# Layer 2's rows copied from SBUF to SBUF, one transfer a row, instead of through device memory

### What does this kernel compute?

```python
x = x + L0(gn(x)); x = x + L1(gn(x))
# layer 2: a filter of 3 x 3 taps, of its own for every point, made from a small image of x
x = x + _dyn_conv(gn(x), wt, 3)        # out += xp[:, :, dh:dh+h, dw:dw+w] * wt[:, :, dh*3+dw]
# layer 3: Hartley transforms over rows and columns of each channel
cos_part = dht2(v); sin_part = dht2(flip(v)); phase = arctan2(sin_part, cos_part)   # v = gn(x)
x = x + idht2(out_dht) * cos(phase)    # out_dht: the low modes of cos_part, mixed by the weights
```

### What does the change do?

The batches and the memory `x3` go. For every tile, once it is added, SyncE issues one transfer for each of its eight rows (four rows, two halves): it reads 512 bytes of that row from each of 64 partitions of `T` and writes the 32 KB into the one partition of `XY` where layer 3 wants the row. That is 128 transfers in all; the wait at the end is for all of them.

```diff
-    SENT = (0, 4, 8, 12, 14, 15, NT)
-    NQ = len(SENT) - 1
...
-            def rows(q, h):
-                return slice(HR * h + TR * SENT[q], HR * h + TR * SENT[q + 1])
-
-            def back(q):
-
-                sp.wait_ge(x3_stored[q], 32)
-                for h in range(2):
-                    sp.dma_start(XY[rows(q, h)], x3[rows(q, h)]).then_inc(rows_loaded, 16)
-
-            for q in range(NQ):
-
-                sp.wait_ge(acc_ev, SENT[q + 1])
-                for h in range(2):
-                    sp.dma_start(x3[rows(q, h)].rearrange("y c x -> c y x"), T[64 * h:64 * h + 64, rows(q, 0)]
-                                 ).then_inc(x3_stored[q], 16)
-                if q:
-                    back(q - 1)
-            back(NQ - 1)
-            sp.wait_ge(rows_loaded, 32 * NQ)
+            for n in range(NT):
+
+                sp.wait_ge(acc_ev, n + 1)
+                for r in range(TR * n, TR * n + TR):
+                    for h in range(2):
+                        sp.dma_start(XY[HR * h + r:HR * h + r + 1, :, :], T[64 * h:64 * h + 64, r, :]).then_inc(rows_loaded, 16)
+            sp.wait_ge(rows_loaded, 16 * W)
             sp.wait_ge(ahead_loaded, 16 * len(ahead))
...
-    x3 = scratch("x3_dram", (B, W, C, W))
```

More of the change, by code:

```diff
@@ L1433, in _, with layer2_apply @@
                 v.tensor_copy(YE[0:C, (S2 + 1) * h, :], half[:, 1 + (R2 - 1) * h, 1:1 + S2]).then_inc(edges_ready, 1)
-def layer2_apply(nc, R, WP, image, ahead, gn3, x3):
+def layer2_apply(nc, R, WP, image, ahead, gn3):
     NAP = S2 + 1
@@ L1468, in layer2_apply @@
         P = ctx.enter_context(nc.psum_tensor("d_P", [128, 8, 512], F32))
-        x3_stored = [sem("x3_stored%d" % q) for q in range(NQ)]
         rows_loaded = sem("rows_loaded")
@@ L1702, in _, with layer2 @@
             v.tensor_copy(gn3[:, :, :], P[:, 7, 128:128 + 2 * C].rearrange("p (s c) -> p s c", s=2)).then_inc(rows_ready, 1)
-def layer2(nc, R, BS, norm, WP, ident, gsum, ahead, gn3, x3, k):
+def layer2(nc, R, BS, norm, WP, ident, gsum, ahead, gn3, k):
     with ExitStack() as ctx:
@@ L1713, in layer2 @@
         layer2_small(nc, R, BS, norm, WP, image, k)
-        layer2_apply(nc, R, WP, image, ahead, gn3, x3)
+        layer2_apply(nc, R, WP, image, ahead, gn3)
 NM = 16
@@ L2124, in program @@
     B = x.shape[0]
-    def scratch(name, shape):
-        return nc.dram_tensor(name, shape, F32, kind="Internal").ap()
-    x3 = scratch("x3_dram", (B, W, C, W))
     stored = nc.alloc_semaphore(name="out_stored")
@@ L2150, in program @@
         ahead += [(WP[:, CHP * n:CHP * n + CHP], k["w_pairs"][:, CHP * n:CHP * n + CHP]) for n in range(NCH - 1)]
-        layer2(nc, R, BS, norm, WP, ident, gsum, ahead, gn3, x3[0], k)
+        layer2(nc, R, BS, norm, WP, ident, gsum, ahead, gn3, k)
         layer3(nc, R, (WP, cas2, casup, csum, cinv1, ident), gn3, out[0], k, stored)
```

### What did one profiled run look like?

One profiled execution on the slowest core, in us unless ns is written; L12 is line 12 of the kernel. 1 busy time (PEld: TensorE's weight loads), 2 busy tenths in 40 slices (PEclk: granted clock), 3 DMA queues, 4 the chain that ended last, 5 costly groups with the idle time before them and its releaser, 6 DMA issues. The chain is left out here.

```text
span 1080.8 us, 12862 instructions; the slowest of 8 cores (1073.2 to 1080.8 us)
## 1 busy us (share of the span) xinstructions
PE 891.5 (82%) x4698; PEld 678.7 (63%) x4698; DVE 727.5 (67%) x1043; ACT 357.0 (33%) x542; POOL 370.9 (34%) x258
## 2 busy tenths in 40 slices
PE   0567898999667999999999984876699962989995
PEld 0455697999625888877888862334144422879992
DVE  3799969786248488799886435114899961798206
ACT  3378749473075341222211110002611110763000
POOL 0000000000000007777778309001887841894005
PEclk9989999899878999999999996999999985998557
DMA  8000000000431000000000009002402593000005
GB/s 173 0 1 1 1 2 1 1 1 1 106 80 42 0 1 1 1 1 1 1 1 1 1 1 153 1 1 80 169 1 52 95 142 122 2 1 2 1 1 156
DMA packets 40271, 37.68 MB, mean 35 GB/s; under 512 B 20529, under 2 KB 38161, under 8 KB 38450
## 3 DMA queue, kind: packets, MB, share of 16 engines
q1 hardware_dynamic: 38434, 36.39, 15.4%
q10 hardware_dynamic: 1776, 0.47, 0.3%
HBM read 28.46 MB, written 8.39 MB: 34 GB/s over the span
## 5 line engine op out<-in xcount | busy, mean ns | idle before, releaser
L1056 POOL TENSOR_TENSOR lines<-lines,b_PROD 128x1024 f32<-128x1024 f32 x64 | 156.7, 2448 | 121.9 <-DVE b_PROD L1157 115.5
L221 DVE TENSOR_TENSOR a_D<-a_iota,a_COORD 128x1024 f32<-128x1024 f32 x96 | 116.7, 1217 | 20.7 <-PE a_P L389 20.7
L314 ACT ACTIVATE a_D<-a_D 128x1024 f32<-128x1024 f32 x96 | 105.3, 1097 | 52.8 <-DVE a_D L221 52.5
L389 PE MATMUL a_P<-a_D 128*128 128x128 f32 x768 | 100.1, 283 | 25.1 <-DVE a_D L539 22.3
L389 PEld LDWEIGHTS a_P<-a_D 128*128 128x128 f32 x768 | 92.8, 194 | 39.8 <-DVE a_D L539 33.5
L1050 POOL MEMSET lines<- 128x1152 f32 x2 | 2.1, 1057 | 324.6 <-POOLq L58 324.6
L1157 DVE SCALAR_TENSOR_TENSOR b_PROD<-b_P,b_b3m,b_Y 128x1024 f32<-128x1024 f32 x64 | 81.8, 1281 | 29.3 <-PE b_P L1034 29.1
L940 PE MATMUL b_P<-b_G,b_W0P 128*128 128x512 f32 x288 | 91.5, 404 | 6.1 <-ACT b_W0P L845 6.1
L1667 DVE TENSOR_TENSOR WP<-d_P,g_G 128x512 f32<-128x512 f32 x144 | 90.6, 684 | 4.3 <-PE d_P L1591 3.5
L406 PE MATMUL a_P<-lines,a_XT 128*128 128x128 f32 x768 | 89.3, 280 | 4.5 <-ACT lines L320 3.1
L406 PEld LDWEIGHTS a_P<-lines,a_XT 128*128 128x128 f32 x768 | 88.8, 197 | 5.6 <-issue 5.6
(11 more groups left out here) (320 smaller groups left out, 1509.5 us busy)
## 6 DMA issues: line engine op xcount, KB each, us to landing
WP<-in_w_pairs_dram SPq DMA_DIRECT2D x4, 2080.0 KB, 13.5
a_D<-in_x_dram SPq DMA_DIRECT2D x8, 512.0 KB, 12.6
lines<-in_x_dram SPq DMA_DIRECT2D x8, 512.0 KB, 14.1
out_dram<-lines SPq DMA_DIRECT2D x4, 1024.0 KB, 5.4
WP<-in_blocks_dram SPq DMA_DIRECT2D x12, 288.0 KB, 6.8
x_dram<-lines SPq DMA_DIRECT2D x6, 512.0 KB, 5.5
lines<-x_dram SPq DMA_DIRECT2D x6, 512.0 KB
a_XT<-in_interp_dram SPq DMA_DIRECT2D x1, 768.0 KB, 6.6
```

The costliest lines, as they stand in the source:

```text
L221: return nc.vector.tensor_tensor(D[:, g % UN], bc(iota[:, :].unsqueeze(1).unsqueeze(1), [128, 2, GR, 128]), bc(COORD[:, :, at:at + GR].uns ...
L314: nc.scalar.activation(flat(g), flat(g), ACT.Abs).then_inc(abs_ready, 1)
L389: mm = nc.tensor.matmul(P[:, ROWS[g % 4], 128 * r:128 * r + 128], D[:, g % UN, 0, r, :], D[:, g % UN, 1, r, :], start=True, stop=True)
L1056: nc.gpsimd.tensor_tensor(pair(T, p), pair(T, p), PROD[:, (p * ADDS + t - 1) % NS], ALU.add).then_inc(added, 1)
```

### How long did it take before?

| | us |
|---|---|
| median of 3 runs | 1083.86 (1080.0 to 1093.38) |
| profiled execution | 1082.72 |
| its span, slowest core (all cores 1073.2 to 1080.8) | 1080.8 |
| PE busy | 891.5 (82%) |
| VectorE busy | 727.5 (67%) |
| GpSimd busy | 370.9 (34%) |
| DMA, mean of the span | 35 GB/s |

### What happened to the run time?

Run time went down by 1.0%.

| | before | changed |
|---|---|---|
| median, us | 1084.41 (1080.0 to 1093.38) | 1072.5 (1069.91 to 1107.88) |
| ratio | | 0.9899, 95% interval 0.9869 to 0.9929 |
| profiled execution, us | 1082.72 | 1072.5 |
| its span, slowest core | 1080.8 | 1070.4 |
| memory read / written, MB | 28.46 / 8.39 | 24.27 / 4.19 |

The memory traffic fell by 4.19 MB each way: 128 rows of 32 KB that are no longer stored and loaded.

The account below looks back on a forecast made before the run. Transfers alone were taken to bound the end of layer 2: from 882.0, 5.2 us of issues and about 3 us of landing put layer 3 near 892 instead of 908, 15 us less. Predicted 1069 us, range 1063 to 1121.

Parts of the forecast that it names:

- The transfers alone set the end of layer 2: End of layer 2: engines wait about 21 us for the last store, the loads behind it and the barrier.
- Two rows are written at once when the halves take turns: Row transfers into XY: two rows written at once, near 0.7 us a row; 0.78 allowed without a backlog.
- The loads of before took 1.26 us a row: Last eight loaded rows before the change: 10.1 us after issue, 26 GB/s, limited by few partitions or few DMA engines.
- The rival, rows written one after the other: Row transfers at 1.2 us each: 128 rows last 154 us, to 945, kernel 1121 us; slower by over 2%: chance 0.36.
- Issuing is what the pace hangs on: SyncE's queue: 0.65 us an issue, eight issues 5.2 us, just inside the 6.2 us between tiles.
- the sum: End of layer 2: behind 882.0 come 5.2 us of issues and about 3 us for the last landing; layer 3 near 892.
- Layer 3 starts about 10 us behind the last tile's signal: End of layer 2: last store issued at 882.0, layer 3 starting near 892 instead of 908.
- The last landing: End of layer 2: the last row transfer lands about 3 us behind the issues, an estimate.
- 15 us less in all: Whole kernel: layer 3 starting near 892 instead of 908 was counted as 15 us less, giving 1069 us.

### Why was the prediction right?

The outcome in one sentence: the change took the store, the wait for it and the loads of whole rows out of the end of layer 2, so that layer 3 starts 11.5 us behind the last tile instead of 24 to 28, and the kernel takes 1072.5 instead of 1084.4 us (ratio 0.990, interval 0.987 to 0.993).

- **The transfers alone set the end of layer 2.** Right. On core 5 the copy that completes the factors of the normalisation started 21.8 us before layer 3 (886.25 and 908.01), and starts 6.5 us ahead of it now (884.44 and 890.93); VectorE waited for the barrier for 21.5 us and now for 6.2.

- **Two rows are written at once when the halves take turns, near 0.7 us a row, so the queue keeps up.** Right, and this decided between a gain and a loss. With the same 128 transfers in another order, four rows of one half and then four of the other, DMA ran at 30 GB/s with all engines taken, 1.1 us a row, and layer 3 began 48 to 57 us behind the last tile; the kernel took 1116 us. In the changed order the rate is 53 GB/s while the queue issues. So four neighbouring partitions set a limit even with all 16 engines at work. Reading from one half is not that limit: the stores of before read 95 GB/s from each half at the same time. The Trainium skill, page "SBUF — State Buffer", section "Door 1: The DMA port swizzle", says that four neighbouring partitions share a port, for which it gives 27.6 GB/s, and that 64 further on is another port. The 30 GB/s here are close to that, 9% above. The same page of the Trainium skill says in its section "Can I just issue two DMAs to hit both halves?" that two transfers at a time, one to each half, gain only 6% over a single one. This case does not bear that out for short transfers in turn: 53 GB/s against 30.

- **The loads of before took 1.26 us a row, 26 GB/s, because too few engines or too few partitions were at work.** This reading was wrong, and the outcome did not hang on it. The prediction divided the last wait of 10.1 us by the eight rows of the last tile. But in that stretch the rows of the last two tiles were under way (core 5 before, 893.5 to 906 us):

```profile
DMA packets 147, 0.58 MB, mean 46 GB/s; under 512 B 27, under 2 KB 131, under 8 KB 131
...
q1 hardware_dynamic: 147, 0.58, 21.8%
```

The 16 pieces not under 8 KB (147 less 131) are the 16 whole rows of the two tiles: at most 0.78 us a row, 42 GB/s, with the time of about 3.5 of the 16 engines. So the old loads already ran faster than the 30 GB/s that rows to four neighbouring partitions reached; whether engines or partitions limited them is not shown.

- **The rival, rows written one after the other, 1.2 us each, 1121 us.** It did not come, but it was no fiction: the other order of two loops brought it, with 1.1 us a row and 1116 us. Its price came from the misread loads, so that it lay so near is luck.

- **Issuing is what the pace hangs on: 0.65 us each, eight in 5.2 us.** Right. Measured are 4.83 us for the eight of a tile; with half the bytes in each transfer an issue still took 0.59 us. The last two tiles come 3.6 us apart, not 6.2, which the sum had not minded: the last issue ended 6.2 us behind the first moment at which it could begin (880.2 to 886.4), not 5.2.

- **Layer 3 starts about 10 us behind the last tile's signal, some 15 us earlier.** Right in size: on core 5 10.7 us (880.2 to 890.9), so 17.1 us earlier, of which 1.8 are due to an earlier last tile. The last landing, estimated at 3 us, took 2.9. The sum had a gap of its own: 882.0, 5.2 and 3 make 890.2, not 892, and 892 instead of 908 is 16 us less, not 15; the slack covers the barrier, which it did not price and which took about 1.6 us (889.3 to 890.9). Of the 14 us or so by which this stretch shortened, the route of the last tiles is not all: with only the last two tiles sent directly and the others through memory, layer 3 began 19 to 21 us behind the last tile, and the kernel kept a ratio of 0.993. The prediction named the last store and the loads behind it as one cost; but about 8 of the 14 us were won only with the earlier loads gone too, which were still under way when the last rows were issued.

- **15 us less in all.** Measured were 11.9, between the medians. What is missing was given back in layer 3: in the profiled execution it took 179.5 us on the slowest core instead of 172.8, and over 175 on five cores. These are the cores whose granted clock was 0.50 to 0.60 from 80 to 90 us behind its start, where the others, and all cores before, have 0.67. A second measurement of the same kernel gave 15.0 us (1083.86 to 1068.86, ratio 0.9875, interval 0.9813 to 0.9936); there three cores took over 175 us, and none of them was the slowest. Single cores of kernels that wait 20 to 55 us before layer 3 show the same, so the loss is not shown to belong to the change.

### What carries over to other kernels?

Where a hand-over between two stages goes through memory, look at what stands in the queue when the last piece is ready: the last store and load are one part of the wait, the earlier loads that are still under way can be the larger, as here with 8 of 14 us. Short transfers that each fill one partition are worth it if neighbours in time write to partitions far apart; here the order of two loops was worth 44 us (1116.1 us, one execution, against 1072.5). Then the count of issues, at 0.6 us each, decides, and it has to fit between two tiles.

### What did the runs show of the hardware?

- Transfers to four neighbouring partitions ran at 30 GB/s with all 16 DMA engines taken for the whole of 100 us; in turn with partitions 64 further on at least 53 GB/s, where issuing was the limit.
- A transfer's issue on the SyncE queue took 0.58 to 0.6 us in the median, with 64 pieces of 512 bytes and with 32 of them.
- TensorE's granted clock in layer 3 differs between executions of the same kernel: 0.81 to 0.83 on all eight cores from 20 to 30 us behind its start in one, 1.00 on all eight in another, both behind about 11.5 us between the last tile and layer 3.
- Layer 3 took over 175 us on just those cores, of all seven profiles, whose granted clock was below 0.67 from 80 to 90 us behind its start, with TensorE busy all the time.
